# Two decoder layers on one core: statistics of one batch a step and turns of the identity in setup; a new order of scores, values and heads in grouped attention

## The diff under test

The setup loads the causal tables (they were loaded at the start of causal attention) ahead of the first weights, and its TensorE turns the identity 16 times. In causal attention the statistics of batches 4 to 15 are made one batch a step in the steps 0 to 11, in three pieces put at three places of VectorE's step, instead of in three chunks of four. In every attention the small write `pass_wait` ahead of `bn_stats` and `bn_aggr` goes. In grouped attention VectorE normalises the heads behind the first maxima and behind the update of x instead of ahead of them, and TensorE projects the values ahead of the second scores and turns h ahead of the last scores.

```diff
--- before.py
+++ after.py
@@ -60,6 +60,10 @@


 SEMAPHORES = 54
+TABLES = 2 * 16 + P + 2


 class Core:
@@ -81,7 +85,9 @@
         self.grouped_columns = ctx.enter_context(nc.sbuf_tensor("grouped_columns", [P, 3 * EC + 8], F32))
         self.grouped_row = ctx.enter_context(nc.sbuf_tensor("grouped_row", [1, EMBED], F32))
         self.mask = ctx.enter_context(nc.sbuf_tensor("mask", [P, BATCHES], mybir.dt.uint8))
+        self.causal_constants = ctx.enter_context(nc.sbuf_tensor("causal_constants", [P, TABLES], F32))
         self.constants_loaded = ctx.enter_context(nc.semaphore("constants_loaded"))
+        self.tables_loaded = ctx.enter_context(nc.semaphore("tables_loaded"))


         self.region = [ctx.enter_context(nc.sbuf_tensor("weights_even", [P, 10240], F32)), None]
@@ -108,7 +114,6 @@
         self.h = self.sbuf("h", [P, EMBED], F32)
         self.hT = self.sbuf("hT", [P, EC, P], F32)
         self.stats = self.sbuf("stats", [P, 6], F32)
-        self.passed = self.sbuf("passed", [P, 1], F32)
         self.mean_var = self.sbuf("mean_var", [P, 2], F32)
         self.h_ready = self.sem("h_ready")
         self.hT_filled = self.sem("hT_filled")
@@ -157,15 +162,9 @@
                        ACT.Copy).then_inc(self.hT_ready, 1)


-    def pass_wait(self, dve):
-        dve.tensor_scalar(self.passed[:, :], self.core.minus_half[:, 0:1], 1.0, None, ALU.mult)
     def dve_statistics(self, dve, b, chain):

-        self.pass_wait(dve)
         chain(dve.bn_stats(self.stats[:, :], self.core.batch_x(b)))
-        self.pass_wait(dve)
         chain(dve.bn_aggr(self.mean_var[:, :], self.stats[:, :]))
         dve.tensor_scalar(self.core.column(self.core.mean, b), self.mean_var[:, 0:1], 1.0, None, ALU.mult)
         chain(dve.tensor_scalar(self.core.column(self.core.variance, b), self.mean_var[:, 1:2], LN_EPS,
@@ -190,14 +189,23 @@
         self.variance_ready, self.rstd_ready = layer.sem(f"{name}_variance_ready"), layer.sem(f"{name}_rstd_ready")

     def dve(self, dve, first, k=1):
-        core, columns = self.core, slice(first, first + self.batches)
+        self.dve_take(dve, first, k)
+        self.dve_aggregate(dve, first, k)
+        self.dve_columns(dve, first, k)
+    def dve_take(self, dve, first, k):
         for j in range(self.batches):
-            last = dve.bn_stats(self.stats[:, j, :], core.batch_x(first + j))
+            last = dve.bn_stats(self.stats[:, j, :], self.core.batch_x(first + j))
         last.then_inc(self.stats_ready, 1)
+    def dve_aggregate(self, dve, first, k):
         dve.wait_ge(self.stats_ready, k)
         for j in range(self.batches):
             last = dve.bn_aggr(self.mean_var[:, j, :], self.stats[:, j, :])
         last.then_inc(self.mean_var_ready, 1)
+    def dve_columns(self, dve, first, k):
+        core, columns = self.core, slice(first, first + self.batches)
         dve.wait_ge(self.mean_var_ready, k)
         dve.tensor_scalar(core.mean[:, columns].unsqueeze(2), self.mean_var[:, :, 0:1], 1.0, None, ALU.mult)
         dve.tensor_scalar(core.variance[:, columns].unsqueeze(2), self.mean_var[:, :, 1:2], LN_EPS, None, ALU.add)\
@@ -214,6 +222,8 @@
 LEFT_BY_ONE, LEFT_BY_PAIR, LEFT_BY_QUAD = BATCHES - 1, BATCHES - 2, BATCHES - 4


+IDLE_TURNS = 16

 CONSTANTS = 4 * 16

@@ -236,6 +246,7 @@
                              x_dram[batches].rearrange("b p e -> p b e")).then_inc(core.x_loaded[c], 16)
                 if c == 0:
                     sp.dma_start(core.ident[:, :], ident_dram).then_inc(ident_loaded, 16)
+                    sp.dma_start(core.causal_constants[:, :], dram["causal_constants"]).then_inc(core.tables_loaded, 16)
                     load_weights(sp, core, 0, weights[0])
             sp.dma_start(core.gains[:, :], dram["gains"]).then_inc(core.constants_loaded, 16)
             sp.dma_start(core.grouped_columns[:, :], dram["grouped_columns"]).then_inc(core.constants_loaded, 16)
@@ -255,6 +266,12 @@
             act.wait_ge(ident_loaded, 16)
             act.activation(core.ident_bf[:, :], core.ident[:, :], ACT.Copy)
             act.activation(core.minus_ident_bf[:, :], core.ident[:, :], ACT.Copy, scale=-1.0)
+        @block.tensor
+        def _(pe):
+            pe.wait_ge(ident_loaded, 16)
+            for k in range(IDLE_TURNS):
+                pe.transpose(core.banks[0][:, 0:P], core.ident[:, :], core.ident[:, :])

         @block.vector
         def _(dve):
@@ -312,7 +329,7 @@
             return part.rearrange(pattern, **sizes) if pattern else part
         wqk = place(EC * 2 * EMBED, "p (c n) -> p c n", c=EC)
         wv, wo = (place(EC * EMBED, "p (c n) -> p c n", c=EC) for k in range(2))
-        constants = sbuf("constants", [P, dram["causal_constants"].shape[1]])
+        constants = core.causal_constants
         cosine, sine = constants[:, 0:D], constants[:, D:2 * D]
         later = constants[:, 2 * D:2 * D + P]
         parity = constants[:, 2 * D + P:]
@@ -339,7 +356,7 @@
         bank_scores, bank_scoresT, bank_out = core.banks[0:2], core.banks[2:4], core.banks[4]
         bank_h, bank_qk, bank_qkT = core.banks[5:8]

-        constants_loaded, constants_ready = sem("constants_loaded"), sem("constants_ready")
+        constants_ready = sem("constants_ready")
         qk_filled, qk_read, qk_ready = sem("qk_filled"), sem("qk_read"), sem("qk_ready")
         qkT_filled, q_bf_ready, q_own_ready = sem("qkT_filled"), sem("q_bf_ready"), sem("q_own_ready")
         k_ready, k_bf_ready = sem("k_ready"), sem("k_bf_ready")
@@ -351,12 +368,12 @@
         heads_chain, heads_ready = sem("heads_chain"), sem("heads_ready")
         headsT_filled, headsT_ready = sem("headsT_filled"), sem("headsT_ready")
         weights_high, weights_low, weights_split = sem("weights_high"), sem("weights_low"), sem("weights_split")
-        chunk_statistics = Statistics(layer, "chunk", CHUNK)
+        single = Statistics(layer, "single", 1)
         block = ctx.enter_context(nc.Block())

-        def chunk_at_end_of(t):
-            return t + 3 if isinstance(t, int) and t + 3 in range(1, CHUNKS) else None
+        def measured_in(t):
+            return t + CHUNK if 0 <= t < BATCHES - CHUNK else None

         def begins(b):
             return isinstance(b, int) and b < 2
@@ -376,7 +393,6 @@
         @block.sync
         def _(sp):
             layer.clear_last_layers_semaphores(sp)
-            sp.dma_start(constants[:, :], dram["causal_constants"]).then_inc(constants_loaded, 16)
             load_weights(sp, core, n + 1, next_weights)

         @block.gpsimd
@@ -387,7 +403,7 @@
             pool.wait_ge(constants_ready, 1)
             for s in range(2):
                 pool.memset(values[s][:, :, D:D + 1], 1.0)
-            pool.wait_ge(constants_loaded, 16)
+            pool.wait_ge(core.tables_loaded, 16)
             pool.tensor_copy(mask_qk[:, :], later[:, :]).then_inc(constants_ready, 1)

             def mask_maxima(b, s, pair):
@@ -421,8 +437,8 @@
                     mask_maxima(t + 1, 1 - s, 0)
                 if batch_there(t - 2) and not left_to_next(t - 2):
                     layer.pool_rstd(pool, t - 2, STATISTICS_STEPS)
-                if chunk_at_end_of(t) is not None:
-                    chunk_statistics.pool_rstd(pool, CHUNK * chunk_at_end_of(t), chunk_at_end_of(t))
+                if measured_in(t) is not None:
+                    single.pool_rstd(pool, measured_in(t), t + 1)
             batches(pool, step)

         @block.scalar
@@ -442,7 +458,7 @@
             turned = bank_qkT.rearrange("p (x c t) -> p x c t", x=2, c=EC)

             def narrow_queries_and_own_keys(b, s):
-                act.wait_ge(constants_loaded, 16)
+                act.wait_ge(core.tables_loaded, 16)
                 act.wait_ge(qkT_filled, b + 1)
                 act.wait_ge(scores_filled, nonneg(SLOTS * (b - 1)))
                 for h in range(2):
@@ -520,7 +536,7 @@

             def multiply_by_tables(b):

-                dve.wait_ge(constants_loaded, 16)
+                dve.wait_ge(core.tables_loaded, 16)
                 dve.wait_ge(qk_filled, b + 1)
                 source = bank_qk.rearrange("p (h x i) -> p h x i", x=2, i=HALF)
                 with_sin = qk_sin.rearrange("p (h x i) -> p h x i", x=2, i=HALF)
@@ -575,27 +591,31 @@

             def step(t, s):
                 if batch_there(t + 2):
+                    if t + 2 >= CHUNK:
+                        dve.wait_ge(single.rstd_ready, t + 2 - CHUNK + 1)
                     layer.dve_normalise(dve, t + 2)
                 if batch_there(t + 1):
                     add_turned(t + 1)
                 if batch_there(t):
                     row_maxima(t, s, 1)
                     take_high(t, s)
+                if measured_in(t) is not None:
+                    dve.wait_ge(core.x_loaded[measured_in(t) // CHUNK], 16)
+                    single.dve_take(dve, measured_in(t), t + 1)
                 if batch_there(t - 2):
                     update_x(t - 2)
                 if batch_there(t + 1):
```

(28 more changed lines are left out.)

## What the kernel has to compute

```python
def _layernorm(x, axis=-1, eps=1e-05):
    m = jnp.mean(x, axis=axis, keepdims=True)
    v = jnp.var(x, axis=axis, keepdims=True)
    return (x - m) / jnp.sqrt(v + eps)
...
    x = x + _L0_attn_ref(_layernorm(x, axis=-1), L0_attn_Wqkv, L0_attn_Wout)    # causal, 16 heads of 16, rotary
    x = x + _L0_xattn_ref(_layernorm(x, axis=-1), ctx_1024, ...)
    x = x + _L0_ffn_ref(_layernorm(x, axis=-1), ...)
    x = x + _L1_attn_ref(_layernorm(x, axis=-1), L1_attn_Wq, ...)               # grouped, 32 heads of 8, 8 key groups
    x = x + _L1_xattn_ref(_layernorm(x, axis=-1), ctx_1024, mask_BxS2_bf1, ...)
    x = x + _L1_ffn_ref(_layernorm(x, axis=-1), ...)
```

## Where the time went without the edit

| what | number |
|---|---|
| profiled execution: time; its span | 1601.65 us; 1599.8 us |
| busy in the span: PE, DVE, ACT, POOL | 1493.5, 1034.3, 962.4, 724.0 us |
| setup ends, causal attention's first h (L143) starts | 8.62 us |
| causal attention's first matmul (L667), its wait ended by the DMA of its weights and by h | 9.39 us |
| projection of queries and keys (L688), four 128x512 matmuls, second batch, start; duration | 22.68 us; 1.98 us |
| mean granted TensorE clock 9 to 20 us; 20 to 30; 29 to 32 | 1.00; 0.96; 0.54 |
| one steady step of causal attention (L667 on h at 103.46, again at 113.99) | 10.53 us |
| one steady step of grouped attention (L2425 at 925.34, again at 936.61) | 11.27 us |
| PE busy in 860 to 1010 us, the steady steps of grouped attention | 134.94 of 150 us |

### One profiled run, no edit

How to read it: one execution, slowest core, us unless ns; L and a number is a source line. 1 busy time by engine, 2 the same in 40 slices (tenths; PEclk the granted TensorE clock), 3 DMA queues, 4 the chain that set the end, 5 groups by cost and what they waited for, 6 DMA issues and landing times. The chain is left out here.

```text
span 1599.8 us, 30144 instructions
## 1 busy us (share of the span) xinstructions
PE 1493.5 (93%) x10240; PEld 1216.6 (76%) x10240; DVE 1034.3 (65%) x2403; ACT 962.4 (60%) x2591; POOL 724.0 (45%) x876
## 2 busy tenths in 40 slices
PE   5999889999999999899997889899999999979998
PEld 2666568888888888688874555489999999867886
DVE  4676667777777777454446777655565666668876
ACT  2766567777777777332226777577777777632221
POOL 3666535555555555222333333113344443447775
PEclk9999999999999999899999999999999999999999
DMA  6000020000000000000012000020000000000000
GB/s 240 2 2 2 1 93 5 3 5 3 5 3 4 3 3 3 22 1 1 1 37 96 1 2 1 21 82 8 8 8 8 8 5 1 1 1 14 14 14 14
DMA packets 15609, 29.82 MB, mean 19 GB/s; under 512 B 1505, under 2 KB 12002, under 8 KB 14690
## 3 DMA queue, kind: packets, MB, share of 16 engines
q1 hardware_dynamic: 15458, 27.89, 4.8%
HBM read 25.79 MB, written 2.10 MB: 17 GB/s over the span
## 5 line engine op out<-in xcount | busy, mean ns | idle before, releaser
L1387 POOL TENSOR_TENSOR weights_even<-weights_even,cross_reciprocal 128x512 f32<-128x512 f32 x64 | 66.6, 1041 | 202.4 <-DVE cross_reciprocal L1606 202.4
L921 POOL TENSOR_TENSOR weights_odd_early<-weights_odd_early,cross_reciprocal 128x512 f32<-128x512 f32 x64 | 66.7, 1042 | 197.7 <-DVE cross_reciprocal L1059 197.7
L1466 ACT ACTIVATE weights_even<-bank,cross_shift 128x128 f32<-128x128 f32 x256 | 90.7, 367 | 79.8 <-DVE cross_shift L1598 79.8
L1122 PEld LDWEIGHTS bank<-ident,weights_odd_early 128*128 128x128 f32 x768 | 94.0, 141 | 45.4 <-issue 32.9
L1122 PE MATMUL bank<-ident,weights_odd_early 128*128 128x128 f32 x768 | 115.9, 274 | 3.0 <-DVE weights_odd_early L1042 2.4
L962 ACT ACTIVATE weights_odd_early<-bank,cross_shift,cross_q_rms 128x128 f32<-128x128 f32 x256 | 113.5, 455 | 2.2 <-DVE cross_shift L1036 2.2
L1848 POOL TENSOR_TENSOR mlp_low_inner<-mlp_inner,mlp_high_inner 128x512 fp32r<-128x512 f32 x36 | 48.8, 1354 | 130.4 <-ACT mlp_high_inner L1890 130.4
L2343 DVE TENSOR_REDUCE grouped_maxima<-bank 128x4 bf16<-128x512 f32 x128 | 82.3, 684 | 34.6 <-PE bank L2425 27.0
L1596 DVE TENSOR_REDUCE cross_maxima<-bank 128x4 f32<-128x512 f32 x64 | 44.1, 690 | 84.5 <-PE bank L1726 84.5
L401 POOL TENSOR_TENSOR causal_masked_maxima<-causal_maxima,causal_constants 128x512 bf16<-128x512 bf16 x64 | 67.1, 1070 | 55.9 <-DVE causal_maxima L546 55.9
L955 ACT ACTIVATE weights_odd_early<-bank 128x512 f32<-128x512 f32 x64 | 38.3, 599 | 86.9 <-PE bank L1122 86.9
(11 more groups left out here) (349 smaller groups left out, 5292.7 us busy)
## 6 DMA issues: line engine op xcount, KB each, us to landing
weights_odd_early<-in_weights SPq DMA_DIRECT2D x2, 3072.0 KB, 15.2
weights_even<-in_weights SPq DMA_DIRECT2D x2, 2560.0 KB, 11.7
weights_even<-in_weights SPq DMA_DIRECT2D x2, 1732.0 KB, 8.8
weights_odd_late<-in_weights SPq DMA_DIRECT2D x2, 1536.0 KB, 9.5
x<-in_x SPq DMA_DIRECT2D x4, 512.0 KB, 8.0
out<-mx_result SPq DMA_DIRECT2D x16, 128.0 KB, 1.7
weights_even<-in_weights SPq DMA_DIRECT2D x2, 512.0 KB, 5.7
cross_context<-in_context SPq DMA_DIRECT2D x16, 64.0 KB, 1.8
```

The source lines that it names most:

```text
L921: pool.tensor_tensor(probs[x], probs[x], reciprocal[x][:, :].unsqueeze(2).to_broadcast([P, PER, P]), ALU.mult).then_inc(probs_divided, 1)
L1122: last = pe.transpose(bank[:, j * P:(j + 1) * P], source, core.ident[:, :])
L1387: pool.tensor_tensor(probs[x], probs[x], reciprocal[x][:, :].unsqueeze(2).to_broadcast([P, JOBS, P]), ALU.mult).then_inc(probs_divided, 1)
L1466: last = act.activation(probs[x][:, j, :], bank_scores[x][:, j * P:(j + 1) * P], ACT.Exp, scale=SCALE, bias=shift[x][:, j:j + 1], accum_ou ...
```

## On the chip

About level: a run takes 0.27% less time than it did.

| | median | range | runs |
|---|---|---|---|
| before | 1604.29 us | 1600.79 to 1606.83 | 13 |
| changed | 1599.82 us | 1594.60 to 1605.15 | 13 |

The ratio is 0.9973, 95% interval 0.9962 to 0.9984: 4.5 us faster, where 9 us were forecast. The profiled execution took 1600.8 us.

A forecast was written before the change was run, and what follows sets the result against it. TensorE was taken as busiest where the change acts, its short idle times ending on VectorE. Fill 7.0, minus causal steps 1.6, plus grouped attention 3.5 gave about 9 us, so 1597 us, range 1589 to 1605.

The forecast's parts named there:

- faster by over 0.5%: Whole kernel: the outcome given chance 0.52, against 0.42 for within 0.5% and 0.06 for slower.
- Statistics off the fill: Causal fill: without the four-batch statistics blocks, TensorE's waits for h shrink by about 2.0, 1.3 and 1.5 us, 4.8 in all.
- Turns of the identity: Setup: sixteen turns spend the first projection's slow time, 1.8 us back, 0.8 given for later setup end, one more for other matmuls.
- Column writes in the steady causal step: Causal steady steps: two column writes between tables and heads cost about 0.15 us a step, 1.6 us in all.
- Small writes ahead of bn_stats and bn_aggr: Removing the two small writes of pass_wait frees VectorE where it idles anyway: nothing gained.
- Grouped attention: Values' projection fills the 0.40 us hole, gaining nothing; most of the 0.71 us wait goes: 0.25 us over 14 steps, 3.5 us.

## Looking back

### Why the prediction was half right: the fill came, the grouped step did not

The kernel became 4.5 us faster (1604.3 to 1599.8 us; ratio 0.9973, 0.9962 to 0.9984), inside the range of 1589 to 1605 us, but half of the 9 us forecast, and so not the outcome that was given the best chance (faster by over 0.5%). The forecast of 1597 us was counted from 1606.15 us, the median of three runs; thirteen runs gave 1604.3, so the time missed by 2.8 us and the gain by 4.5.

**Main cause.** The gain has two sources. In the causal fill (the first steps of causal attention, in which its pipeline fills) VectorE no longer holds TensorE up with statistics of four batches: the normalised fifth batch (the fifth h) starts at 44.4 us instead of 50.2 (at 44.4 to 46.1 in six profiles with the new fill, against 50.2 and 50.4 without it). With the grouped attention left as it was, this and all that goes with it (turns in setup, tables loaded early, small writes gone) made the kernel 3.0 us faster (0.9985, 0.9974 to 0.9997). The new order in grouped attention alone made it 6.5 us faster (0.9955, 0.9941 to 0.9970), though its steady step gains only 0.04 us: what its trace shows is the border to the masked cross attention, 75.0 us from the last update of one stage to the first of the next instead of 77.0, because the first matmuls there run at 2.4 GHz.

Together they gave 4.5 us and not the sum, and much of that goes with the clock of TensorE. Over the 89 runs whose clock is on record (33 of before, 56 of the others), a straight line with one slope and a level for each kernel fits the span with 0.47 us more for each microsecond that (1 - mean granted clock) x 1600 us is larger, with 1.3 us left over. At equal clock the changed kernel is 3.9 us faster, the causal part alone 2.2, the grouped order alone 2.2 (standard errors 0.4, 0.4 and 0.7): these add up. Most of the other 4.3 us of the grouped order alone is its higher mean clock, 0.9854 against 0.9803 (0.0051 x 1600 us x 0.47 = 3.8 us), which the full change had only in part (0.9819). Such a comparison has two limits: fitted alone, the kernels have slopes from 0.35 to 0.88, and where a change itself raises the clock, as at this border, it takes that part of the gain away. Whether the order raised the mean clock of its five runs is not shown.

**Statistics off the fill: right.** The forecast gave 4.8 us for three four-batch blocks, from TensorE's waits of 3.84, 1.32 and 1.55 us. They fell to 1.84 us and twice to none, 4.9 us; with the clock's part, which differs from profile to profile, the fifth h came 4.1 to 5.8 us earlier.

**Turns of the identity: wrong.** It was said that 16 of them in setup spend the slow time of the first projection and bring 2 us net. The first projection took 3.76 us behind them, and 3.78 without. With the turns taken out, the fifth h came at 44.9 us, within the 44.4 to 46.1 us of the five profiles with them. Over all runs it is less clear: the kernel without them took 1599.4 us against 1599.8, but at equal clock it is 1.4 us slower (standard error 0.7, four runs). The 0.8 us charged for a later end of setup did not come either: the first h starts at 9.05 to 9.54 us with the turns and at 9.35 without. The Trainium skill, "TensorE: Matmul & The Clock Gate", Part 4: PE-mode transpose, states that a transpose does not count as TensorE being busy in the way a matmul does. By that rule the projection stays slow: three profiles of five agree (3.76, 3.78, 3.78 us), two do not (3.20 and 2.75 us). In the last of them the first turn of h, with only the identity's turns ahead of it, already took 0.41 us instead of 0.66, so turns can bring the fast clock. The Trainium skill, on that page in Part 1: The HAM clock gate, says that how many matmuls are slow at a start varies from run to run, and these five profiles, of kernels alike up to there, agree.

**Column writes in the steady causal step: right, too dear.** They write a batch's mean and variance. Forecast 0.15 us a step and 1.6 us; measured 0.10 a step (10.63 against 10.53 us), 1.0 us between the fifth and the last h. With the two writes moved ahead of VectorE's wait for the projection the step fell to 10.51 us.

**Small writes ahead of bn_stats and bn_aggr: wrong.** Their removal was priced at nothing, as VectorE idles there. Without them the normed cross attention loses 0.05 us in each 27.17 us step, 0.6 us from first to last update; putting them back into the changed kernel restored 393.0 us and gave the fastest kernel, 1595.3 us (0.9953, 0.9935 to 0.9972). At equal clock that is 2.4 us better than the changed kernel (standard error 0.6); only 0.6 us of it is seen in the trace, the rest is open. The masked cross attention lost the same writes and did not become longer.

**Grouped attention: wrong step.** The forecast counted 0.25 us a step, 3.5 us; measured 0.04. It put the projection of the values into the 0.40 us hole ahead of the second scores at no price. But the projection is longer than the hole: the scores behind it start 0.59 us after it, where only 0.47 us lay between the point at which it could start and the old start of the scores. So they start 0.13 us later (3.92 us after the start of the projection of keys and queries, before 3.79), and VectorE's maxima and their turn with them. With the values' projection alone put back behind the scores the step was 11.10 us, 0.17 under the old order: so much the rest of the reorder gains, where 0.25 was forecast. The last steps became longer, 19.7 instead of 19.1 us over the last three intervals. And the forecast did not look at the borders of the stage, where the gain of the new order lies; that its sum fell into the range is in part luck. With the old order, the masked cross attention began for the most part at 1.2 GHz in both profiles (24 matmuls in 4.88 and 4.85 us), with the new one at 2.4 GHz in five of six (2.92 us; the sixth, with the projection of the values put back, 4.54). At the other border, from the last update of the gated MLP to the first of the grouped attention, the old order took 46.2 and 46.3 us. The new one took 44.6 and 44.7 us in the two profiles with the same granted clock (0.94 from 830 to 884 us), 46.3 at 0.91 with the grouped order alone, and 49.1 to 52.0 in the three that had 0.75 to 0.81; the changed kernel's own profile is the worst of them.

What stays open: which part of the order makes the border fast (the values' place is the suspect, on one profile), why the grouped stage's start falls to the low clock in some runs, what loading the tables early does by itself, and how removing a small write slows a stage that has time to spare on that engine.

### What to carry to other kernels

Compare the whole time of what is moved with the hole that it goes into: 0.59 us of work in a place of 0.47 us delayed the scores, the maxima and their turn by 0.13 us in each step. Put small writes ahead of a wait of their engine, not behind it: the same two column writes cost 0.12 us a step behind the wait and nothing ahead of it. And when a kernel's runs differ by 10 us with the clock of TensorE, compare kernels at equal clock too and look at the first matmuls of each stage before a difference of 4 us is given to an instruction.

### What the runs showed of the hardware

The runs of one and the same kernel spread over 10.6 us, and the time follows the mean granted clock: 1594.6 to 1595.9 us at 0.985 to 0.986, 1601.1 to 1605.2 us at 0.977 to 0.978. At the start the profile reads 1.00 while matmuls run at half speed (3.78 against 1.98 us for the same four). In these profiles their duration, and not the clock column, tells the clock at the start. bn_stats in the masked cross attention took 417 to 418 ns behind the small write and 427 to 428 ns (medians) without it, and that stage did not become longer; in the normed one it took 416 to 418 ns both ways, so the 0.05 us of its step do not come from there.
